# A router's logits from stationary weights in four column quarters of the array

### What does this kernel compute?

```
def _L0_ffn_ref(x, router_w, router_b, expert_w, expert_b):
    router_probs = jax.nn.softmax(x @ router_w + router_b, axis=-1)     # (B, N, 8)
    top_p, top_i = jax.lax.top_k(router_probs, K)                       # K = 2
    top_p = top_p / jnp.sum(top_p, axis=-1, keepdims=True)
    expert_out = jnp.einsum('bnd,edc->bnec', x, expert_w) + expert_b
    gathered = jnp.take_along_axis(expert_out, top_i[..., None], axis=2)
    return jnp.einsum('bnk,bnkc->bnc', top_p, gathered)
...
t = t + _L0_ffn_ref(_ln_t(t), ...)
```

### What was edited?

The router's full fp32 weights (128 x 8, padded with zeros to 32 columns) become the stationary operand. The moving operand is a new fp32 copy of the normalised tokens, z3_full, which ScalarE makes from PSUM in one more pass after z3_hi. Four products, one for each block of 32 tokens of every tile, write four blocks of 32 PSUM partitions, each from its own quarter of the array's columns. VectorE transposes the result in blocks of 32 x 32, so that tokens lie on partitions, in place of the addition of the halves. The split of the router's weights goes, and the wait for z3_lo on TensorE moves from the router to the experts; VectorE makes z3_lo only when z3_full is there.

```diff
@@ TensorE
                 if live(g):
-                    wait_for(pe, z3_lo_ready, g)
+                    wait_for(pe, z3_full_ready, g)
...
-                    for t in range(TILES):
-
-                        tok, both_parts = slice(t * P, (t + 1) * P), hidden[1][:, t * 2 * E:(t + 1) * 2 * E]
-                        pe.matmul(both_parts, z3_hi[:, tok], rout_parts[:], start=True, stop=False)
-                        last = pe.matmul(both_parts[:, 0:E], z3_lo[:, tok], rout_parts[:, 0:E], start=False, stop=True)
+                    for j in range(QUADS):
+                        last = pe.matmul(hidden[1][j * BLOCK:(j + 1) * BLOCK, 0:P], full_rout[:], tokens_of(z3_full, j),
+                                         start=True, stop=True, tile_position=(0, j * BLOCK))
                     last.then_inc(router_done, 1)
...
+                    wait_for(pe, z3_lo_ready, g)
                     for c in range(CHUNKS):
@@ a helper
+        def tokens_of(t, j):
+
+            return t[:].rearrange("c (t j r) -> c j t r", t=TILES, j=QUADS)[:, j]
@@ ScalarE
                     act.activation(z3_hi[:], turn_b[:], ACT.Identity, bias=1.0).then_inc(z3_hi_ready, 1)
+                    wait_for(act, router_done, g - 1)
+                    act.activation(z3_full[:], turn_b[:], ACT.Identity, bias=1.0).then_inc(z3_full_ready, 1)
@@ VectorE
                     wait_for(dve, z3_hi_ready, s - 4)
+                    wait_for(dve, z3_full_ready, s - 4)
                     dve.scalar_tensor_tensor(z3_lo[:], turn_b[:], 1.0, z3_hi[:].bitcast(F32), ALU.add, ALU.subtract
...
-                    parts = hidden[1][:, 0:TILES * 2 * E].rearrange("p (t h e) -> p t e h", t=TILES, h=2)
                     wait_for(dve, router_done, s - 4)
-                    dve.tensor_reduce(logits[:], parts, mybir.AxisListType.X, ALU.add).then_inc(logits_ready, 1)
+                    dve.transpose(logits[:].rearrange("p t e -> p (t e)"), hidden[1][:, 0:P]).then_inc(logits_ready, 1)
...
-                        last = dve.max(top_logit[:, t, :], logits[:, t, :])
+                        last = dve.max(top_logit[:, t, :], logits[:, t, 0:E])
...
-                        last = dve.max_index(top_index[:, t, :], top_logit[:, t, :], logits[:, t, :])
+                        last = dve.max_index(top_index[:, t, :], top_logit[:, t, :], logits[:, t, 0:E])
```

More of the change, by code:

```diff
@@ L139, in metaformer_layer @@
         exp_lo = sb("exp_lo", [P, E * C], F32R)
-        rout_parts = sb("rout_parts", [P, 2 * E], F32R)
         whiten = sb("whiten", [P, C])
@@ L151, in metaformer_layer @@
         full_exp = sb("full_exp", [P, E * C])
-        full_rout = sb("full_rout", [P, E])
+        full_rout = sb("full_rout", [P, BLOCK])
         x_in = sb("x_in", [P, SLOTS, TOKENS])
@@ L176, in metaformer_layer @@
         z3 = sb("z3", [P, TILES, C])
+        z3_full = sb("z3_full", [P, TOKENS])
         z3_hi = sb("z3_hi", [P, TOKENS], F32R)
         z3_lo = sb("z3_lo", [P, TOKENS], F32R)
-        logits = sb("logits", [P, TILES, E])
+        logits = sb("logits", [P, TILES, BLOCK])
         top_logit = sb("top_logit", [P, TILES, 8])
@@ L214, in metaformer_layer @@
             sem(n) for n in ("x_tok_ready", "z1_ready", "silu_ready", "z2_ready", "z2_hi_ready"))
-        z2_full_ready = sem("z2_full_ready")
+        z2_full_ready, z3_full_ready = sem("z2_full_ready"), sem("z3_full_ready")
         relu_ready, squared_ready = sem("relu_ready"), sem("squared_ready")
@@ L683, in prepare_mix @@
                     dve.tensor_tensor(full_exp[:, part], means[:], raw_exp[:, part], ALU.add)
-                dve.tensor_tensor(full_rout[:], rout_means, raw_rout[:], ALU.add).then_inc(full_ready, 1)
+                dve.tensor_tensor(full_rout[:, 0:E], rout_means, raw_rout[:], ALU.add).then_inc(full_ready, 1)
             def prepare_experts():
@@ L689, in prepare_experts @@
                 dve.wait_ge(weights_split, 1)
-                dve.tensor_copy(exp_hi[:], full_exp[:])
-                dve.tensor_copy(rout_parts[:, 0:E], full_rout[:]).then_inc(weights_hi_ready, 1)
+                dve.tensor_copy(exp_hi[:], full_exp[:]).then_inc(weights_hi_ready, 1)
                 dve.wait_ge(weights_hi_ready, 2)
-                dve.tensor_tensor(exp_lo[:], full_exp[:], exp_hi[:].bitcast(F32), ALU.subtract)
-                dve.tensor_tensor(rout_parts[:, E:], full_rout[:], rout_parts[:, 0:E].bitcast(F32), ALU.subtract
-                                  ).then_inc(weights_split, 1)
+                dve.tensor_tensor(exp_lo[:], full_exp[:], exp_hi[:].bitcast(F32), ALU.subtract).then_inc(weights_split, 1)
             def pair_statistics(src, row, pairs=range(TILES // 2)):
@@ L879, in _ @@
                 pool.memset(eps_rows[:, row, :], eps)
+            pool.memset(full_rout[:], 0.0)
             pool.memset(minus_half[:], -0.5).then_inc(constants_ready, 1)
```

### What did one profiled run look like?

The page is one execution under the profiler, slowest core; times in us unless marked ns, Lnnn a source line. Parts: engine busy times, 40 slices in busy tenths (PEclk is TensorE's granted clock), DMA queues, the critical chain, the costliest instruction groups (busy, mean ns, idle before and its releaser), DMA issues.

```text
span 2171.4 us, 49211 instructions
## 1 busy us (share of the span) xinstructions
PE 2112.3 (97%) x13404; PEld 1843.4 (85%) x13404; DVE 1947.6 (90%) x6548; ACT 1791.3 (82%) x4356; POOL 1122.1 (52%) x1550
## 2 busy tenths in 40 slices
PE   4999999999999999999999999999999999999998
PEld 2888888888888888888888888888888888888887
DVE  5898999999999999999999999999999999999975
ACT  3888888888888888888888888888888888888874
POOL 1355555555555555555555555555555555555543
PEclk8999999999999999999999999999999999999999
DMA  2488998998998998998899899899899899889977
GB/s 66 88 161 169 179 177 173 177 180 172 177 178 174 176 180 172 177 180 171 174 181 177 171 177 178 174 178 177 172 177 180 173 176 179 173 172 180 174 147 141
DMA packets 241032, 366.88 MB, mean 169 GB/s; under 512 B 27363, under 2 KB 159715, under 8 KB 224868
## 3 DMA queue, kind: packets, MB, share of 16 engines
q0 software_dynamic: 91008, 297.84, 73.9%
q1 hardware_dynamic: 149988, 68.63, 12.6%
HBM read 35.01 MB, written 33.55 MB: 32 GB/s over the span
## 4 chain that ended last, share of the span: by engine, by line
PE 55%; POOL 14%; issue 13%; DMA 10%; DVE 4%; ACT 3%; POOLq 1%; SPq 0%; DVEq 0%; ACTq 0%
PE psum L435 14%; DMA weighted<-weighted 10%; PE psum L376 9%; PE psum L377 9%; PE psum L378 9%; POOL rstd L937 7%; PE psum L410 6%; PE psum L498 3%; PE psum L506 3%; ACT z L558 2%; PE psum L463 2%; DVE bn L700 2%; PE psum L462 2%; POOL rstd L918 2%; POOL weighted L891 1%
## 5 line engine op out<-in xcount | busy, mean ns | idle before, releaser
L558 ACT ACTIVATE z<-t,shift,rstd 128x128 f32<-128x128 f32 x1024 | 420.6, 484 | 172.3 <-POOL shift L940 172.3
L435 PE MATMUL psum<-wvalue,squared 128*128 128x128 f32 x4096 | 532.5, 278 | 1.1 <-issue 0.6
L435 PEld LDWEIGHTS psum<-wvalue,squared 128*128 128x128 f32 x4096 | 486.9, 192 | 45.9 <-DVE weighted L841 40.4
L841 DVE TENSOR_TENSOR weighted<-psum,gates 128x1024 f32<-128x1024 f32 x384 | 465.4, 1212 | 52.3 <-PE psum L378 40.1
L376 PE MATMUL psum<-exp_hi,z_hi 128*128 128x512 f32 x1024 | 417.2, 407 | 1.0 <-DVE weighted L841 1.0
L377 PE MATMUL psum<-exp_lo,z_hi 128*128 128x512 f32 x1024 | 406.5, 397 | 0.0
L378 PE MATMUL psum<-exp_hi,z_lo 128*128 128x512 f32 x1024 | 404.9, 395 | 0.0
L887 POOL DMA_DIRECT2D weighted<-weighted x378 | 398.6, 1060 | 4.1 <-issue 4.0
L937 POOL TENSOR_TENSOR rstd<-var_eps,minus_half 128x12 f32<-128x12 f32 (+1 forms) x129 | 330.5, 2562 | 36.2 <-DVE var_eps L710 36.2
L599 ACT ACTIVATE relu<-psum 128x512 f32<-128x512 f32 x512 | 305.1, 596 | 16.2 <-PE psum L378 2.6
L604 ACT ACTIVATE squared<-relu 128x512 f32<-128x512 f32 x512 | 308.7, 632 | 0.0
(11 more groups left out here) (99 smaller groups left out, 4214.4 us busy)
## 6 DMA issues: line engine op xcount, KB each, us to landing
weighted<-weighted POOLq DMA_DIRECT2D x126, 1024.0 KB, 9.0
weighted<-weighted POOLq DMA_DIRECT2D x126, 512.0 KB, 4.7
x_in<-in_x SPq DMA_DIRECT2D x512, 64.0 KB, 2.2
t<-x_tok POOLq DMA_DIRECT2D x128, 256.0 KB, 6.0
out<-y_out SPq DMA_DIRECT2D x512, 64.0 KB, 1.6
weighted<-weighted POOLq DMA_DIRECT2D x126, 256.0 KB, 6.8
weighted<-x POOLq DMA_DIRECT2D x126, 256.0 KB, 4.0
raw_exp<-in_expert_w SPq DMA_DIRECT2D x1, 512.0 KB
```

Of the source, the lines that this page charges most:

```text
L435: last = pe.matmul(value[:, t * C:(t + 1) * C], squared[:, j, t * P:(t + 1) * P], wvalue[:, j, :], start=(j == 0), stop=(j == HB - 1))
L558: last = act.activation(dst[:, t, :], src[:, t, :], ACT.Identity, bias=shift[:, row, t:t + 1], scale=rstd[:, row, t:t + 1])
L841: dve.tensor_tensor(weighted[:, q, :, t * C:(t + 1) * C], expert_pairs[t % PAIRS].rearrange("p (e c) -> p e c", e=E), gates[:, t, :].unsqu ...
```

### What were the times without the change?

| what | before |
|---|---|
| device time, median of 3 | 2172.95 us |
| profiled execution: time, span | 2173.21 us, 2171.4 us |
| granted TensorE clock, mean | 0.995 |
| TensorE busy | 2112.3 us (97%) |
| VectorE busy | 1947.6 us (90%) |
| ScalarE busy | 1791.3 us (82%) |
| GpSimd busy | 1122.1 us (52%) |
| DMA queue of GpSimd, share of 16 engines | 73.9% |
| chain that ended last | PE 55%, POOL 14%, issue 13%, DMA 10%, DVE 4%, ACT 3% |

### What was predicted before the run?

It took TensorE, busy 97% of the span, as the bound; of 0.45 us saved at the router, waiting for ScalarE left 0.05 us a step, 6 us in all: 2167 us, 8 times in 10 between 2148 and 2186.

### Faster or slower?

The edit hardly moved the run time (+0.33%).

The kernel after takes 2178.68 us (median of 11 runs), the kernel before 2172.36 us in the same comparison: a ratio of 1.0033 with a 95% interval of 1.0024 to 1.0043. The change makes the kernel 6.3 us slower. The profiled execution of after took 2177.77 us, its span is 2175.9 us.

A forecast was written before the change was run, and what follows sets the result against it.

The forecast's parts named there:

- TensorE as the bound: Whole loop: TensorE, busy 97% of the span, sets the length of a step, 16.2 us, 128 times.
- as tight as TensorE itself: Path from GpSimd's shift over ScalarE, judged by waits for z ahead of line 410, 42.9 us in all; no more gain expected.
- The router on four column quarters: Router's products on TensorE: four fp32 products side by side take 0.35 us with loads and layout change, 0.45 us less.
- The way to a slower kernel that it named: Router on TensorE: quarters don't overlap, at least 0.08 us a step longer, 10 us, ending at 2183 us; slower: chance 0.33.
- ScalarE's extra pass: ScalarE before z1: 0.27 us idle swallows most of the 0.50 us pass; z1's turn starts at 56.05, not 56.10.
- VectorE's transpose: VectorE after the router: a 0.22 us reduction traded for a transpose a quarter the size of a 0.70 us one: nothing.

### Why was the prediction wrong?

**TensorE as the bound: this step failed.** The prediction took 97% of busy time as proof that TensorE sets the length of a step, and counted a gain on TensorE as a gain of the kernel. The step was closed by a ring on GpSimd's queue of summing DMAs. In the kernel before, a mean step of 16.38 us is made up of 4.32 us from GpSimd's rstd (the instruction that opens a step) to the first packet, 10.75 us in which the 16 DMA engines add up the experts' outputs and add x_tok, the input tokens, to the tile t1 without a gap, and 1.31 us from the last packet to the next rstd. Unused bytes ahead of x1 and `weighted`, the sources of the other sums, so that both start at multiples of 512 bytes, with no instruction changed, took the kernel before from 2169.6 to 2145.1 us, and only then did TensorE hold 89% of the chain. The prediction saw that ScalarE's path from GpSimd's shift was "as tight as TensorE itself", but did not ask what set the shift.

**The main cause of the measured 6.3 us is an address that the prediction did not look at.** The new list of tiles moves x_tok by 32 bytes, from byte 61440 to byte 61472 of a partition. The 2 KB packets that add it to t1 go from 0.178 to 0.187 us, eight for each DMA engine, on the ring that closes the step; its stretch of transfers grows from 10.75 to 10.84 us, and the looped step with it from 16.381 to 16.463 us. The kernel before with 32 unused bytes ahead of x_tok and nothing else takes 2180.0 us in place of 2169.6 (ratio 1.0045, 1.0031 to 1.0059). The whole change with x_tok back at a multiple of 512 takes 2172.2 us on the same chip (1.0010, 1.0001 to 1.0019), where the change as it was made has a ratio of 1.0033: about two thirds of the loss are gone. The start of the source counts, by all that the runs show: in that kernel t1 and `weighted` both start 192 bytes past a multiple of 256, and the packets out of x_tok into t1 took 0.178 us, those out of `weighted` into `weighted` 0.187 us. The Trainium skill, page "DMA: Bandwidth & Descriptors", section "How a descriptor splits into AXI transactions", says that where a descriptor does not start at a multiple of 256 bytes, its first transaction starts at the multiple below, and the bytes ahead of the start are fetched for nothing. The traces agree: 61440 is such a multiple and 61472 is not, and neither is the 132416 at which `weighted` starts in the kernel before, whose 2 KB packets took 0.187 us there and 0.178 us once it began at a multiple of 512. That these bytes are the reason is not shown by them, and no run here used a multiple of 256 that isn't one of 512.

**The sum over the whole span.** The 96 looped steps that were measured took 7.8 us more; the first 16 steps (263.35 to 261.63 us) and the tail (320.3 to 319.0 us) gave 3.1 us back, and the start before them 0.2 us; the spans differ by 4.5 us (2171.4 and 2175.9).

**The router on four column quarters: right in the mechanism, less in the size.** The prediction expected the quarters to work side by side and to save 0.45 us a group. The first records of the four products start within 0.02 us and all eight lie within 0.43 us. TensorE's busy time fell by 39.4 us, which is 0.31 us for each of 128 groups, two thirds of what was expected. The way to a slower kernel that it named, quarters that do not overlap, did not happen.

**ScalarE's extra pass takes most of the gain back: right about the path to z1, which did not set the time.** The prediction worked out that one more pass on ScalarE (the fp32 copy of the tokens) leaves the turn of z1 only 0.05 us earlier; it is turned 0.10 us earlier after rstd, and waits 0.18 us for ScalarE. With x_tok at a multiple of 512, taking the pass out brought z1 another 0.11 us forward and left the looped step at 16.40 us. It still made the kernel 3.9 us faster (2168.3 us, level with the kernel before: 0.9996, 0.9987 to 1.0005), and the traces do not show where those 3.9 us lie. With all sources at multiples of 512 the step is 0.058 us shorter with the change than without it. That this is close to the 0.05 us of the prediction is luck: by its stretches that step too is the ring of the sums, and the times (ratios 0.9864 and 0.9887 to the kernel before) are not clear of each other.

**VectorE's transpose: right that it is nothing.** It takes 0.31 us where the reduction took 0.22. The printed chain of the kernel after passes over it, but that stretch of the chain ends in about 3 us in which GpSimd waits for its own DMA, so the difference lies in slack.

**Left open:** the last 0.1% between the change with x_tok at a multiple of 512 and the kernel before. It was gone without ScalarE's extra pass, but no trace shows how the pass costs it.

### What carries over to other kernels?

Before a busy engine is called the bound, follow one step round through each queue of the program and see which ring closes without help from another engine; a DMA queue with back-to-back transfers can do that while TensorE shows 97%. A diff that adds or drops a tile moves every tile declared behind it: compare the start addresses of all tiles that DMAs read before you explain a difference of some tenths of a per cent by the instructions. Where the sources of the transfers on the closing ring can be started at multiples of 512 bytes, a few unused bytes were worth more here (1.1%) than the rewritten router.

### What did the runs show of the hardware?

The start address of a DMA's source in the on-chip memory shows in the time of its packets, in accumulating DMAs within that memory: 0.187 to 0.189 us against 0.178 us for 2 KB where the source does not start at a multiple of 256 and where it starts at one of 512. For 4 KB it was 0.341 to 0.348 against 0.328 us, for 8 KB 0.646 to 0.648 against 0.629 us; there source and destination lie in the same tile and moved together. Starting at 64 bytes past a multiple of 256 (`weighted` in the kernel before, 0.187 us) was about as slow as 32 bytes past one (x_tok after the change, 0.187 us). The destination t1 did not start at a multiple of 256 in any of these kernels, and its transfer was still the fast one (0.178 us) wherever x_tok was aligned.
